# Two-layer graph attention: which engine begins the stores of turned logits in the second attention

**Trace summary.** One profiled execution on the slowest core, in us unless ns is written; L12 is line 12 of the kernel. 1 busy time (PEld: TensorE's weight loads), 2 busy tenths in 40 slices (PEclk: granted clock), 3 DMA queues, 4 the chain that ended last, 5 costly groups with the idle time before them and its releaser, 6 DMA issues. The chain is left out here.

```text
span 2622.7 us, 63266 instructions
## 1 busy us (share of the span) xinstructions
PE 2409.5 (92%) x23473; PEld 1660.3 (63%) x23473; DVE 1775.3 (68%) x4634; ACT 1490.7 (57%) x2207; POOL 330.1 (13%) x364
## 2 busy tenths in 40 slices
PE   6991099999999999999879979999999999999998
PEld 3450099999999999999834435555454544444443
DVE  7887899999999999999945523243343444455553
ACT  3333688888888888887622234443444444444442
POOL 2222300000000000000000012111112222233231
PEclk9995599999999999999989999999999999999999
DMA  6112948474757567471110026565666777788985
GB/s 232 46 47 72 237 117 190 139 182 141 182 149 173 162 152 188 125 194 44 63 52 33 32 82 150 128 150 137 154 156 163 161 178 186 190 200 203 221 205 140
DMA packets 685297, 377.28 MB, mean 144 GB/s; under 512 B 417088, under 2 KB 644928, under 8 KB 683072
## 3 DMA queue, kind: packets, MB, share of 16 engines
q1 hardware_dynamic: 685120, 375.03, 56.3%
HBM read 182.98 MB, written 91.29 MB: 105 GB/s over the span
## 5 line engine op out<-in xcount | busy, mean ns | idle before, releaser
L797 PE MATMUL bank<-xs,mask 128*128 128x129 f16 (+1 forms) x16384 | 971.6, 220 | 120.1 <-DVE mask L917 119.9
L797 PEld LDWEIGHTS bank<-xs,mask 128*128 128x128 bf16 x16384 | 953.7, 97 | 138.1 <-issue 128.0
L833 ACT ACTIVATE sign<-f2b,f 128x512 bf16<-128x512 f32 x1024 | 670.3, 713 | 159.1 <-DVE mask L917 150.3
L1448 PE MATMUL bank<-v,pT 128*128 128x512 f16 x3072 | 692.3, 380 | 4.5 <-DMA pT<-low_row 4.5
L917 DVE TENSOR_SCALAR mask<-sign,qm 128x512 bf16<-128x512 bf16 x2048 | 599.9, 346 | 13.8 <-PE bank L797 2.1
L1448 PEld LDWEIGHTS bank<-v,pT 128*128 128x128 f16 x3072 | 300.8, 98 | 340.2 <-DMA pT<-low_row 6.5
L1421 PE MATMUL bank<-hT 128*128 128x512 f16 (+3 forms) x1728 | 368.5, 363 | 5.6 <-PEq L1069 5.6
L907 DVE TENSOR_TENSOR sign<-sign,aT 128x1024 bf16<-128x1024 bf16 x512 | 349.5, 683 | 8.8 <-ACT sign L833 8.8
L1546 DVE CUSTOM_DVE_ANT_0 pr<-bank,neg 128x512 f32<-128x512 f32 (+3 forms) x144 | 93.0, 646 | 344.9 <-PE bank L1421 334.1
L1568 DVE TENSOR_TENSOR low_row<-pr,high_row 128x1024 f16<-128x1024 f32 x128 | 163.5, 1278 | 227.4 <-ACT high_row L1504 227.2
L1483 ACT ACTIVATE e_row<-bank 128x512 f32<-128x512 f32 (+2 forms) x136 | 76.0, 559 | 411.2 <-DVE cmax L1546 411.1
(11 more groups left out here) (135 smaller groups left out, 1517.3 us busy)
## 6 DMA issues: line engine op xcount, KB each, us to landing
stage<-in_adj_dram SPq DMA_DIRECT2D x128, 512.0 KB, 4.5
adj_scratch<-row_bf SPq DMA_DIRECT2D x128, 256.0 KB, 2.7
neg<-adj_scratch SPq DMA_DIRECT2D x256, 128.0 KB, 2.6
e_scratch<-e_col SPq DMA_DIRECT2D x112, 256.0 KB, 2.4
x_in<-in_x_dram SPq DMA_DIRECT2D x8, 1024.0 KB, 7.2
y_scratch<-y_sb SPq DMA_DIRECT2D x32, 256.0 KB, 2.0
f2b<-f_scratch SPq DMA_DIRECT2D x32, 256.0 KB, 4.4
y<-y_scratch SPq DMA_DIRECT2D x8, 1024.0 KB, 5.8
```

The source lines that it names most:

```text
L797: op = nc.tensor.matmul(slot(h % 2, i), mask[:, t4, br, it * P:(it + 1) * P], xs[:, h, bass.ds(q * 4 + t4, 1), br, pt, 0:XW].rearrange("p ...
L833: last = nc.scalar.activation(sign[:, q % 2 * 2 + u, j, :], f2b[:, h % 2, :], ACT.Sign, bias=k.f12[:, h, bass.ds(q * 4 + 2 * u + j, 1)])
L1448: last = nc.tensor.matmul(bank[6 + t % 2][:], pT[:, g // 2, a, g % 2 * 4 + j, :], v[:, b, g * 4 + j, :], start=(g == 0 and j == 0 and a == b),
```

**Starting point.**

| what | value |
|---|---|
| time, median of 3 runs | 2623.94 us (2623.84 to 2627.7) |
| profiled execution, own time | 2624.5 us |
| its span | 2622.7 us |
| TensorE matmul busy, whole span | 2409.5 us (92%) |
| ScalarE busy, whole span | 1490.7 us (57%) |
| VectorE busy, whole span | 1775.3 us (68%) |
| second attention | from about 1524 us to the end |
| stores e_scratch<-e_col of 256 KB | x112, 2.4 us from issue to landing |

**Reference program.**

```python
h = x @ edge_w
e = h @ h.T                               # symmetric, 4096 x 4096
e = jnp.where(adj > 0, e, NEG_BIG)
edge_att = jax.nn.softmax(e, axis=1)
output = adj * (node_att * edge_att) @ (x @ weight)
x = _layernorm(x + output + bias)
```

**Change tried.** The function that begins a store moves from the program of SyncE to that of ScalarE. There it stands behind the copy into e_col (`unload`) and, for chunk 1 of the walk, behind the second half of the exponentials. ScalarE waits for the semaphore of its own copy before it begins the DMA. Sizes, buffers and semaphores stay.

```diff
@@ sync engine
-            def store_turned(t, i):
-                n, rows = TURN[t, i], turned_rows(t, i)
-                sp.wait_ge(s["eT_out"], n + 1)
-                sp.dma_start(eT_r[:, t // IT + i, rows, t * P:(t + 1) * P], e_col[:, n % 2, rows, :]
-                             ).then_inc(e_stored[n % 2], 16)
-
             for t in range(NT):
...
                             load_neg(t * NC + j + 4)
-                    if (t, i - 1) in TURN:
-                        store_turned(t, i - 1)
                     if i % 2 and t:
                         turn_p(t - 1, i // 2)
@@ scalar engine
+            def store_turned(t, i):
+                n, rows = TURN[t, i], turned_rows(t, i)
+
+                act.wait_ge(s["eT_out"], n + 1)
+                act.dma_start(eT_r[:, t // IT + i, rows, t * P:(t + 1) * P], e_col[:, n % 2, rows, :]
+                              ).then_inc(e_stored[n % 2], 16)
+
...
                         unload(t, i - 1)
                     if i == 1 and t:
                         exps(t - 1, 1)
+                    if (t, i - 1) in TURN:
+                        store_turned(t, i - 1)
                     if i in HIGH_AT and t:
                         high(t - 1, HIGH_AT.index(i))
```

**Forecast.** The prediction took TensorE to bound the kernel over most of the second attention, with time to gain only at the ends. It summed 2623.9 - 1.8 + 0.6 = 2622.7 us, between 2618.5 and 2628 us.

**Outcome.**

| | before | after |
|---|---|---|
| median of 20 runs, same chip | 2624.98 us | 2628.84 us |
| range of the runs | 2621.61 to 2628.82 | 2625.77 to 2632.56 |
| profiled execution, its span | 2622.7 us | 2628.1 us |
| matmul busy | 2409.5 us | 2413.9 us |

A forecast was written before the change was run, and what follows sets the result against it.

The forecast's parts named there:

- TensorE bounds the middle; at most 0.5 us can come back there: Second attention, 1600 to 2400 us: TensorE is busy 799.50 of 800 us, so SyncE or ScalarE gains return at most 0.5 us.
- The first idle time is ahead of any store, so the change leaves it: First 76 us of the second attention: TensorE's 10.7 us idle is mostly the wait for first masks, so it stays.
- The bill for ScalarE: Last row tiles: each store adds 0.44 us of issue and a short wait, taking back 0.1 us per tile, 0.6 us.
- 0.3 us back on each of six late row tiles, 1.8 us: Last row tiles: the store's 0.53 us in SyncE's queue comes back in part, about 0.3 us per tile, 1.8 us.
- A store begun by ScalarE may be held while the load drains, 2642 us: Some seven late row tiles: stores held 2.6 us each delay the softmax, 18 us in all; slower by over 0.2%: 0.09.

**Why the prediction missed: 2622.7 us predicted, 2628.84 us measured.**

**Main cause.** The change makes the kernel 3.9 us slower (ratio 1.0015, interval 1.0008 to 1.0022; repeated 1.0014). In the traces it does so at the two ends of the second attention, where TensorE waits, and much of the loss shows as time at the lower clock: over the 11 runs of the repetition the mean granted clock was 0.9673, against 0.9687 over the 27 runs of the kernel before beside them. By an estimate from these two that is 3.8 us, give or take 0.8. At the start, ScalarE now finishes its copy and issues the store before it begins the first exponentials, 1.04 us instead of 0.50 us after the copy began. TensorE's matmuls of row tile 1 then take 38.8 and 39.1 us in the two traces of the change instead of 36.56 us, most of it (1.69 us) a stretch at the lower clock that follows a wait of 3.00 instead of 2.78 us. With the same stores on the same second queue but begun behind the exponentials, row tile 1 took 36.55 us. With the last 10 of the 136 stores left on SyncE besides, the time was that of before (1.0001, interval 0.9992 to 1.0010): 2624.62 us, where the change itself, run beside it, took 2628.59 us. Why those last stores cost time on ScalarE is open.

**The size of the miss.** Of the 6.1 us between forecast and measurement 1.0 us is the base: the forecast started from 2623.9 us, the median of three runs, and twenty runs gave 2624.98 us. The other 5.1 us are a gain of 1.2 us that was forecast and a loss of 3.9 us that came.

**"TensorE bounds the middle; at most 0.5 us can come back there": right but for 0.1 us.** From the matmul at 1589 us to the one at 2337 us both traces take the same time to 0.01 us, with most of the stores inside. Between 2350 and 2360 us the trace after is 0.60 us shorter; of three kernels whose stores there still left by SyncE, two were 0.45 and 0.47 us shorter in that place and one 0.09 us, so not all of it comes from the move.

**"The first idle time is ahead of any store, so the change leaves it": this step failed.** The first wait for masks is ahead of the stores, but TensorE waited again in row tile 1, 2.78 us, for a chain that begins with the first exponentials of ScalarE (then their high half, the low half on VectorE, the next masked chunk and its copies). The bill for ScalarE (0.44 us of issue and a short wait) was sized rightly, at 0.54 us; it was charged only to the last row tiles, as 0.1 us each. In row tile 1 it became 2.2 and 2.6 us in the two traces of the change, mostly by the clock. All six traces with a wait or a store ahead of the first exponentials had 38.1 us or more there; all five without had 36.55 to 36.56 us.

**"0.3 us back on each of six late row tiles, 1.8 us": this failed too.** The forecast was that without a store between the load of the left part and the two transposes, SyncE would issue the next masks sooner. It did not: at row tile 29 they were issued 8.33 us behind the load instead of 8.43 us, and over the last five loads 8.3 to 9.7 us behind instead of 8.4 to 9.0 us. The load landed 7.9 us (8.0 before) behind its issue at row tile 29, and the two transposes together held the queue until about then in both traces. In place of the gain there is a loss. The six traces in which the late stores left by ScalarE need 258.97 to 260.50 us from 2337 us on; the five in which they stayed on SyncE need 257.46 to 258.25 us. The means differ by 1.5 us. Moving only the last 10 stores gave a ratio of 1.0010 (1.0001 to 1.0019). The forecast put 0.6 us on ScalarE's side of these row tiles.

**"A store begun by ScalarE may be held while the load drains, 2642 us": did not happen.** All 136 stores after were issued in 0.34 to 0.44 us each, 19 of them while a load was in flight. This one was begun 1.27 us behind the load for row tile 26:

```profile
2429.06 0.51 SPq L1351 DMA_DIRECT2D pr<-e_scratch  x1
...
2430.33 0.34 ACTq L1492 DMA_DIRECT2D e_scratch<-e_col  x1
```

**The chances.** Within 0.2% was given 0.79, and that is where it ended, though by a loss and not by the forecast gain. The range, up to 2628 us, was too narrow on the slow side, since losses at the two ends were left out of it.

**How far the times bear this out.** The separate parts are near the limit of the runs. The kernel with only the 16 early stores moved gave 1.0008, the one with waits and no moved store 1.0004, the one with a single wait 0.9999; the three with only the late loss in their traces gave 1.0010, 1.0001 and 1.0003. A kernel with both losses in its trace, in which most stores were begun one step later, gave 1.0007 (0.9998 to 1.0016), half of the change's. None but the change itself, its repetition and the last 10 stores alone excludes 1. That both losses together make up the 3.9 us is the reading of eleven traces, not shown by the times of each part. The mean clock over the runs points the same way: with the early stores or all the waits on ScalarE it lost 2.5 to 2.8 us more than before, with only later stores moved or with all stores behind the exponentials 0.6 to 1.6 us, each uncertain by 0.7 to 1.1 us.

**What stays open.** With a single wait ahead of the first exponentials, which cost 0.13 us, the trace had the lower clock in row tile 1 (38.06 us), but neither the ratio (0.9999) nor the mean clock over its 11 runs (0.9683, as before) moved. So how often the clock falls in that place in runs without a trace isn't known; the mean clock of a run does not say where it fell. Why the last row tiles take longer with their stores on ScalarE was not isolated: the wait for the copy is not it (257.83 us with the waits and no moved store), and the time at the lower clock alone is not (10.2 us also in two kernels without the loss).

**What to carry to other kernels.**

An issue moved to a compute engine costs what stands behind it in that engine's program: put it behind the next long operation, not straight behind the copy that it waits for. With that order, and the last stores left where they were, the same move cost nothing that the runs resolve (1.0001, 0.9992 to 1.0010). Before counting a gain from an issue taken out of a queue, look at what else holds the operations behind it: here the masks came no sooner, as the transposes ahead of them ran until the big load landed. Look for the places where the bounding engine waits at all, the second and third such place too, and charge every added wait there first. And compare two traces instruction by instruction: of the 5.4 us between the two spans here 2.0 us lay ahead of the first moved store.

**What the hardware showed.**

- Two of ScalarE's operations overlapped by 0.1 us at their seam (the exponentials began 0.50 us after the start of a 0.60 us copy). With a wait for the copy between them they began 0.63 us after it, 0.13 us later; with that wait and a DMA issue of 0.37 us, 1.04 us after it.
- A few tenths of a microsecond of idle time went together with a loss many times their size: in the five traces in which TensorE idled 2.77 or 2.78 us in the middle of row tile 1 the granted clock stayed at 1.00 there, and in the six with 2.83 to 3.00 us it fell to half for 3.4 us, and row tile 1 took 1.5 to 2.6 us longer. The one with 2.83 us had a longer stretch at half clock just before, and the mean clock of its runs was that of before.
- A second queue gave no faster landing: 2.3 against 2.4 us for the same 256 KB. The Trainium skill, DMA: Bandwidth & Descriptors, section Issuing engines are not separate DMA queues, says that DMAs begun by different engines run on the same 16 DMA engines and interleave; the landing times agree. So does a store begun 1.3 us behind the load for row tile 26: it landed 7.04 us after its issue on the load's own queue and 6.98 us on the other.
